# Last layer norm of a transformer block: rows centred by the sum of the attention output, inverse deviation applied in the last sums, residual and bias on VectorE

## What was changed

The mean of the rows now comes from acc alone, since the rows of h have no mean: ScalarE copies each half of acc (into xn, where the copy is overwritten) and accumulates its sum, VectorE turns the two sums into neg_mean, and then writes xn = acc + neg_mean + h. The rows that are transposed are centred but not divided by the deviation. The statistics are taken from xn later, behind the low parts, and the inverse deviation multiplies acc in the result, at the end. The residual h = xn + row_mean + bias moves from GpSimd to VectorE, and so do the low parts of two chunks of W. TensorE transposes the first sequence after two of the units of the second one and not after three, leaves two units behind it, and transposes the second sequence after one half of the first products, four chunks. The load of the square root's table moves behind the high parts of xn.

```diff
--- before.py
+++ after.py
@@ -66,7 +66,7 @@
 NCHUNKS = LB_CHUNK + 2
 LAST_SPLITS = 3
 
-POOL_LOW = (0, 1, FFN_CHUNK + 1, FFN_CHUNK + 3)
+POOL_LOW = (0, 1)
 
 
 
@@ -764,6 +764,7 @@
     bn = sb("bn", [P, 2, 2, 6])
     mv = sb("mv", [P, 2, 2])
     rstd = sb("rstd", [P, 2])
+    row_sum, row_mean, neg_mean = sb("row_sum", [P, BPC, HALVES]), sb("row_mean", [P, BPC]), sb("neg_mean", [P, BPC])
     vh, vl = sb("vh", [P, BPC, D], F32R), sb("vl", [P, BPC, D], F32R)
 
     qT, prob = sb("qT", [P, 2, GQ, TOK]), sb("prob", [P, 2, GQ, SEQ])
@@ -800,7 +801,8 @@
     inv_ready, prob_ready = sem("inv_ready"), sem("prob_ready")
     p_turned, p_hi, p_lo = sem("p_turned"), sem("p_hi"), sem("p_lo")
     attn_ready, o_hi, o_lo = sem("attn_ready"), sem("o_hi"), sem("o_lo")
-    acc_ready, h_added, hb_ready = sem("acc_ready"), sem("h_added"), sem("hb_ready")
+    acc_ready, sum_ready, mean_ready = sem("acc_ready"), sem("sum_ready"), sem("mean_ready")
+    row_mean_ready, hb_ready = sem("row_mean_ready"), sem("hb_ready")
     ffn_ready, res_ready, stored = sem("ffn_ready"), sem("res_ready"), sem("stored")
 
     def emit(block):
@@ -875,16 +877,6 @@
                 if step < NKV - 1:
                     for j in range(1, JQ):
                         sine_part(nxt + j)
-            for i in POOL_LOW[EARLY_SPLITS:]:
-
-                pool.wait_ge(w_hi, i + 1)
-                g.tensor_tensor(wl[:, w_slot(i), :], raw[:, i % NRAW, :], wh[:, w_slot(i), :].bitcast(F32),
-                                ALU.subtract).then_inc(pool_lo, 1)
-            for b in range(BPC):
-
-                pool.wait_ge(bias_in, 16)
-                pool.wait_ge(xn_ready, 2 * b + 2)
-                g.tensor_tensor(h[:, b, :], h[:, b, :], bias[:], ALU.add).then_inc(hb_ready, 1)
 
         @block.tensor
         def _(pe):
@@ -1085,11 +1077,10 @@
                     wo_units(step, units[:2])
 
 
-            wo_units(NKV - 1, [(2, 0), (3, 0)])
-            wo_units(NKV - 1, [(hq, 1) for hq in range(GQ - 1)])
+            wo_units(NKV - 1, [(2, 0), (3, 0), (0, 1), (1, 1)])
             turn_x(2)
-            wo_units(NKV - 1, [(GQ - 1, 1)])
-            ffn((1, 2))
+            wo_units(NKV - 1, [(2, 1), (3, 1)])
+            ffn((1, 0))
 
         @block.scalar
         def _(act):
@@ -1114,8 +1105,18 @@
                 act.wait_ge(var_ready, n + 1)
                 nc.scalar.activation(rstd[:, n % 2:n % 2 + 1], rstd[:, n % 2:n % 2 + 1], ACT.Sqrt).then_inc(std_ready, 1)
 
-            def x_high(n):
-                for i in range(2):
+            def row_sums(b):
+                for half in range(HALVES):
+                    n = b * HALVES + half + 1
+                    if n < BPC * HALVES:
+                        act.wait_ge(acc_ready, n)
+                    else:
+                        act.wait_ge(chunk_used, FFN_CHUNK)
+                    nc.scalar.activation(xn[:, b, half * BANK:(half + 1) * BANK], acc[:, b, half, :], ACT.Copy,
+                                         accum_out=row_sum[:, b, half:half + 1]).then_inc(sum_ready, 1)
+
+            def x_high(n, halves=range(2)):
+                for i in halves:
                     act.wait_ge(x_turned, 2 * (n - BPC) + i + 1)
                     copy(x_slice(xh, n, i), blocks(turned_bank(n, i)), x_hi)
 
@@ -1216,16 +1217,18 @@
                 if step < NKV - 2:
                     for _ in range(GQ):
                         split()
-            load_sqrt()
-            while n_split < FFN_CHUNK + 2:
-                split()
-            deviation(2)
+            row_sums(0)
             split()
             split()
-            x_high(2)
+            x_high(2, [0])
             split()
+            x_high(2, [1])
+            row_sums(1)
+            x_high(3)
+            split()
+            load_sqrt()
+            deviation(2)
             deviation(3)
-            x_high(3)
             while n_split < LB_CHUNK:
                 split()
             lora_high()
@@ -1252,9 +1255,8 @@
             def partial_statistics(n, halves):
                 b = n % 2
                 for i in halves:
-                    if n >= BPC:
-                        dve.wait_ge(h_added, HALVES * (n - BPC) + i + 1)
-                    v.bn_stats(bn[:, b, i, :], h[:, b, i * BANK:(i + 1) * BANK]).then_inc(bn_step, 1)
+                    x = h[:, b] if n < BPC else xn[:, b]
+                    v.bn_stats(bn[:, b, i, :], x[:, i * BANK:(i + 1) * BANK]).then_inc(bn_step, 1)
 
             def aggregate(n):
                 b = n % 2
@@ -1268,18 +1270,26 @@
                 dve.wait_ge(std_ready, n + 1)
                 v.reciprocal(r, r).then_inc(inv_std, 1)
 
-            def normalise(n):
-                b = n % 2
-                r = rstd[:, b:b + 1]
-                inverse_deviation(n)
-                dve.wait_ge(inv_std, n + 1)
-                for i in range(2):
+            def centre(b):
+                dve.wait_ge(sum_ready, HALVES * (b + 1))
+                v.tensor_scalar(neg_mean[:, b:b + 1], row_sum[:, b, 0:1], row_sum[:, b, 1:2], -1.0 / D,
+                                ALU.add, ALU.mult).then_inc(mean_ready, 1)
+                dve.wait_ge(mean_ready, b + 1)
+                for i in range(HALVES):
                     x = slice(i * BANK, (i + 1) * BANK)
-                    v.tensor_scalar(xn[:, b, x], h[:, b, x], mv[:, b, 0:1], r,
-                                    ALU.subtract, ALU.mult).then_inc(xn_ready, 1)
-
-            def x_low(n):
-                for i in range(2):
+                    v.scalar_tensor_tensor(xn[:, b, x], acc[:, b, i, :], neg_mean[:, b:b + 1], h[:, b, x],
+                                           ALU.add, ALU.add).then_inc(xn_ready, 1)
+
+            def residual(b):
+                dve.wait_ge(bias_in, 16)
+                v.tensor_tensor(row_mean[:, b:b + 1], kept.mean[:, b:b + 1], neg_mean[:, b:b + 1],
+                                ALU.subtract).then_inc(row_mean_ready, 1)
+                dve.wait_ge(row_mean_ready, b + 1)
+                v.scalar_tensor_tensor(h[:, b, :], xn[:, b, :], row_mean[:, b:b + 1], bias[:],
+                                       ALU.add, ALU.add).then_inc(hb_ready, 1)
+
+            def x_low(n, halves=range(2)):
+                for i in halves:
                     dve.wait_ge(x_hi, 2 * (n - BPC) + i + 1)
                     low(x_slice(xl, n, i), blocks(turned_bank(n, i)), x_slice(xh, n, i), x_lo)
 
@@ -1340,17 +1350,6 @@
                                                   xah[:, e, :].bitcast(F32), ALU.mult, ALU.subtract)
                 last.then_inc(xa_lo, 1)
 
-            def add_attention(b):
-                for half in range(HALVES):
-                    n = b * HALVES + half + 1
-                    if n < BPC * HALVES:
-                        dve.wait_ge(acc_ready, n)
-                    else:
-                        dve.wait_ge(chunk_used, FFN_CHUNK)
-                    x = h[:, b, half * BANK:(half + 1) * BANK]
-                    v.scalar_tensor_tensor(x, x, kept.mean[:, b:b + 1], acc[:, b, half, :],
-                                           ALU.add, ALU.add).then_inc(h_added, 1)
-
             def result(n, b, cols):
                 if n < BPC * HALVES - 1:
                     dve.wait_ge(ffn_ready, n + 1)
@@ -1358,7 +1357,8 @@
                     dve.wait_ge(chunk_used, NCHUNKS)
                 dve.wait_ge(hb_ready, b + 1)
                 x = h[:, b, cols]
-                v.tensor_tensor(x, x, acc[:, b].rearrange("q z o -> q (z o)")[:, cols], ALU.add).then_inc(res_ready, 1)
+                v.scalar_tensor_tensor(x, acc[:, b].rearrange("q z o -> q (z o)")[:, cols], rstd[:, b:b + 1], x,
+                                       ALU.mult, ALU.add).then_inc(res_ready, 1)
 
             dve.wait_ge(kept.in_const, 48)
             for i in range(EARLY_SPLITS, NSPLIT + 1):
@@ -1428,18 +1428,23 @@
                 if step < NKV - 2:
                     for _ in range(GQ):
                         split()
-            while n_split < FFN_CHUNK + 2:
-                split()
-            add_attention(0)
+            centre(0)
+            split()
+            x_low(2, [0])
+            split()
+            split()
+            x_low(2, [1])
+            centre(1)
+            x_low(3)
             statistics(2)
-            normalise(2)
-            while n_split < FFN_CHUNK + 4:
-                split()
-            x_low(2)
-            add_attention(1)
             statistics(3)
-            normalise(3)
-            x_low(3)
+            split()
+            residual(0)
+            split()
+            residual(1)
+            inverse_deviation(2)
+            inverse_deviation(3)
+            dve.wait_ge(inv_std, 2 * BPC)
             while n_split < LB_CHUNK:
                 split()
             lora_low()
```

## The program it belongs to

```python
h = tok(log_dt, x, B, inv_A_real, A_imag, 1024)       # S4D kernel, rows of 1024
h = h + attn(layernorm(h), wq, wk, wv, wo)            # 32 heads of 128, 8 KV heads
h = h + ffn(layernorm(h), W, bias, A, Bf, coeffs, scales)

def layernorm(x, eps=1e-05):
    return (x - mean(x)) / sqrt(var(x) + eps)         # over the last axis
def ffn(x, W, bias, A, Bf, coeffs, scales):
    out = einsum('bsd,od->bso', x, W) + bias
    xa = einsum('bsd,erd->ebsr', x, A)
    return out + einsum('ebsr,eor,e->bso', xa, Bf, coeffs * scales)
```

## Baseline

| | before |
|---|---|
| time, median of 3 runs | 367.08 us (366.78 to 367.32) |
| profiled execution: own time, and span of its slowest core | 369.98 us, 368.2 us |
| TensorE matmul busy | 344.5 us (94%) |
| VectorE, ScalarE, GpSimd busy | 251.6, 210.7, 87.0 us |
| TensorE share of the chain that ended last | 84% |
| VectorE share of that chain | 11% |
| granted TensorE clock in the last four of 40 slices, slowest core | 0.8 |

### One profiled run, no edit

The page is one execution under the profiler, slowest core; times in us unless marked ns, Lnnn a source line. Parts: engine busy times, 40 slices in busy tenths (PEclk is TensorE's granted clock), DMA queues, the critical chain, the costliest instruction groups (busy, mean ns, idle before and its releaser), DMA issues.

```text
span 368.2 us, 6466 instructions; the slowest of 8 cores (362.0 to 368.2 us)
## 1 busy us (share of the span) xinstructions
PE 344.5 (94%) x2522; PEld 301.5 (82%) x2522; DVE 251.6 (68%) x394; ACT 210.7 (57%) x401; POOL 87.0 (24%) x96
## 2 busy tenths in 40 slices
PE   6797498999999999999999999999999999879996
PEld 6553376889899899899899989989989987658984
DVE  6769864847678658838837847847856867986413
ACT  3666276256677638737828728737755758625310
POOL 1724705000223013013105103203301311362000
PEclk9789599999999999999999999999999999998888
DMA  7950037597535743653663573563473425753003
GB/s 148 298 150 0 16 76 124 126 306 262 183 115 156 213 147 120 212 134 125 194 191 114 174 228 116 159 205 105 162 228 117 147 99 163 220 173 114 2 0 114
DMA packets 20526, 54.64 MB, mean 148 GB/s; under 512 B 6288, under 2 KB 7696, under 8 KB 20368
## 3 DMA queue, kind: packets, MB, share of 16 engines
q1 hardware_dynamic: 20496, 54.23, 49.4%
HBM read 51.08 MB, written 2.10 MB: 144 GB/s over the span
## 4 chain that ended last, share of the span: by engine, by line
PE 84%; DVE 11%; DMA 1%; ACT 1%; issue 1%; SPq 0%; POOL 0%; DVEq 0%
PE acc L897 12%; PE acc L895 12%; PE acc L896 12%; PE proj L897 11%; PE proj L895 11%; PE proj L896 11%; PE score L1012 4%; DVE lt L433 2%; DVE waves L456 2%; PE turn L1021 2%; DMA freqs<-in_freqs 1%; PE pair L704 1%; PE turn L895 1%; PE turn L897 1%; PE res L716 1%; PE turn L896 1%
## 5 line engine op out<-in xcount | busy, mean ns | idle before, releaser
L1240 DVE TENSOR_TENSOR wl<-raw,wh 128x1024 fp32r<-128x1024 f32 x88 | 108.3, 1247 | 22.3 <-ACT wh L1097 22.1
L1097 ACT ACTIVATE wh<-raw 128x1024 fp32r<-128x1024 f32 x90 | 93.3, 1056 | 33.6 <-PE acc L897 20.6
L895 PE MATMUL proj<-xh,wh 128*128 128x256 f32 x336 | 97.2, 289 | 0.0
L897 PE MATMUL proj<-xh,wl 128*128 128x256 f32 x336 | 95.0, 283 | 0.0
L896 PE MATMUL proj<-xl,wh 128*128 128x256 f32 x336 | 94.9, 282 | 0.0
L896 PEld LDWEIGHTS proj<-xl,wh 128*128 128x128 f32 x336 | 63.9, 190 | 0.4
L895 PEld LDWEIGHTS proj<-xh,wh 128*128 128x128 f32 x336 | 63.8, 190 | 0.4
L897 PEld LDWEIGHTS proj<-xh,wl 128*128 128x128 f32 x336 | 63.7, 190 | 0.0
L1146 ACT ACTIVATE prob<-prob,stat 128x128 f32<-128x128 f32 x64 | 25.0, 391 | 53.9 <-DVE stat L1321 53.9
L858 POOL TENSOR_TENSOR rot<-rot,sin_by 128x256 f32<-128x256 f32 x40 | 32.2, 806 | 77.6 <-ACT rot L1140 77.5
L895 PE MATMUL acc<-wh,oh 128*128 128x512 f32 x128 | 50.3, 393 | 0.0
(11 more groups left out here) (202 smaller groups left out, 503.3 us busy)
## 6 DMA issues: line engine op xcount, KB each, us to landing
raw<-in_stream SPq DMA_DIRECT2D x92, 512.0 KB, 4.5
qsc<-qsc SPq DMA_DIRECT2D x4, 256.0 KB, 4.1
h_rows<-hx SPq DMA_DIRECT2D x8, 128.0 KB, 3.4
h<-h_rows SPq DMA_DIRECT2D x8, 128.0 KB, 3.9
out<-h SPq DMA_DIRECT2D x3, 256.0 KB, 2.1
bias<-in_bias SPq DMA_DIRECT2D x1, 512.0 KB, 5.6
steps<-in_steps SPq DMA_DIRECT2D x1, 384.0 KB, 5.2
out<-h SPq DMA_DIRECT2D x2, 128.0 KB, 2.0
```

The lines of the kernel that those rows point to most:

```text
L895: mm(out, wah, bh, start=start, stop=False)
L897: return mm(out, wal, bh, start=False, stop=stop)
L1097: nc.scalar.activation(dst, src, ACT.Copy).then_inc(done, 1)
L1240: v.tensor_tensor(dst, src, hi.bitcast(F32), ALU.subtract).then_inc(done, 1)
```

## Timing with the edit

New time over old: 0.9847, so faster.

The changed kernel takes 361.35 us (361.01 to 362.11, 4 runs) against 367.14 us of the kernel before: 5.8 us less, a ratio of 0.9847 with a 95% interval of 0.9832 to 0.9861. The profiled execution took 362.11 us, with a span of 360.3 us on its slowest core, number 3. Executions in which one die ran at a clearly lower granted clock than the other are left out of all times and ratios, for every kernel alike.

The account below looks back on a forecast made before the run. TensorE was taken to bound the kernel nearly everywhere; 3.1 us of idle time removed less 0.6 us of new waiting gives 2.5 us, plus 0.4 us for the clock: 364.2 us, range 361.2 to 365.9.

Parts of the forecast that it names:

- the chain to the first transposes would fit behind two units of the output projection: Ahead of the first transposes: second sum (0.8 us at most) and centring (1.39 us), 2.4 us, hidden by 2.8 us; no wait.
- two units behind the transposes would cover the high and low part of xn: Ahead of the first feed-forward product: two units (2.8 us) cover both parts where one (1.4 us) did not; no wait.
- The size of the removed wait: TensorE's idle time on the slowest core: 1.3 us before the first transposes, 1.8 us before the first feed-forward product, 3.1 us.
- The 0.6 us of waiting expected ahead of the second transposes: Second sequence: 12 matmuls (2.8 us) of cover, but ScalarE first ends a weight split and a high part; 0.6 us wait.
- The clock: Where idle TensorE time came before a fall of the granted clock, that fall may go; 0.4 us counted, an estimate.
- 0.8 of the clock at the end: The slowest core's lower granted clock at the end of the kernel, which the forecast said may well stay.
- The 6.2 us between two cores: Difference in the cores' spans in the kernel before, noted along with their granted clocks, 0.958 against 0.986.
- the second wait: TensorE's 1.8 us of idle time before the first feed-forward product, for the low part of xn.
- The warned-of other side: Statistics, residuals and two low parts queue on VectorE ahead of splits; TensorE waits 3 us, 367.5 us; slower had chance 0.05.

## Afterwards

### Why the prediction had the right direction and half the size

The kernel was forecast at 364.2 us, in a range of 361.2 to 365.9, and took 361.35, 5.8 us less than before where 2.9 us were forecast. That is 0.15 us inside the fast end of the range, and 1.2 us of it came from a placement of tensors that the forecast did not have: the direction was reasoned, that the time still fell into the range is in part luck.

**Main cause.** TensorE waited at three places around the last layer norm for VectorE, 3.8 us in all. The waits were that long because VectorE's old chain stood beside GpSimd's work (a low part of 1.22 us took 3.41 us there), and the shorter chain to the transposes removed them: from the last transposes of probabilities to the end a core takes 51.1 us instead of 54.9 us, with the clock at full speed in both. The short chain with the later statistics and residual, but with the old order of TensorE and GpSimd's low parts, came to 52.4 us, and the full changed kernel has no wait at all. The rest of the gain is the clock, which no longer falls behind the waits, 0.3% or 1.1 us, and the placement of tensors, 1.2 us in attention, which the change does not touch. 3.8 + 1.1 + 1.2 is 6.1 us against 5.8 measured; the difference is within what the start of the cores scatters, since they reach the first matmul of attention about 3 us apart and the slowest core sets the time.

**That the chain to the first transposes would fit behind two units of the output projection (six matmuls each): right.** 2.4 us against 2.8 were forecast, no wait. The first half was centred 0.8 us before TensorE came to it; the second sum on ScalarE took 0.7 us with the reading of its result, where 0.8 at most was forecast, and the centring 1.41 us for both halves, where 1.39 was forecast.

**That two units behind the transposes would cover the high and low part of xn: right, but not needed.** With one unit there instead of two the changed kernel took 360.97 us and had no wait either. The new order has no gain of its own as long as VectorE has the low parts of the weight chunks.

**The size of the removed wait: too small, 3.1 us for 3.8 us.** The forecast summed two idle times as the profile lists them. These count from the modelled end of a matmul, 0.39 us after its start, while matmuls that wait for nothing start every 0.23 us; and a third wait of 0.2 us was left out. From start to start, less the pace, the three places lost 1.42, 2.01 and 0.35 us.

**The 0.6 us of waiting expected ahead of the second transposes: wrong.** The forecast had ScalarE held by a weight split and a high part before it could sum the second sequence's acc. In the trace of core 3 the last matmul into that acc started at 322.00 us, and ScalarE started the sums at 322.50 us and was through both in 1.26 us; the first centred half was done about 0.2 us before TensorE came to it, and the transposes started at 325.04 us, 0.25 us behind the matmul before them.

**The clock: right in kind, 0.4 us for 1.1 us.** The forecast gave the fall a small weight and thought that 0.8 of the clock at the end might well stay; it did not. The 6.2 us between two cores that it took along with their clocks were only in part the clock's: 2.2 us lay ahead of attention (it began at 97.45 and 99.69 us), 3.9 us behind it (54.9 and 58.8 us). With the idle time of the kernel before filled by matmuls of no use the clock stayed at 1.00 on all eight cores in the profiled execution, where four had fallen to 0.50 for over 3 us and two to 0.81 to the end, and the kernel took 0.3% less. The Trainium skill, page "TensorE: Matmul & The Clock Gate", section "What's actually happening", says that activity releases the gate and idle time closes it. This trace agrees, 0.50 behind the waits and 1.00 without them, but only on four of the eight cores: cores 0 and 4 had the same waits and stayed at 1.00. On the 0.81, the Trainium skill, page "TensorE: Matmul & The Clock Gate", section "Seeing it yourself", describes a peak-current limiter that takes a whole die to 13/16. Here cores 2 and 3 stood at 0.81 from about 331 us to the end and cores 0 and 1 of the same die at 1.00, so, if this is that limiter, the trace differs on its reach.

**Why the waits were there: half seen.** The forecast named the normalising as held up beside GpSimd (2.75 us), but took the low part of xn ahead of the second wait as late for want of cover, and went on to credit the shorter chain. With GpSimd's late work cut to one column and nothing else changed, normalising took 1.00 us, the low part of a weight chunk 1.22 instead of 3.41 us, and the kernel 363.0 us: 1.1% of the 1.5% gain. But that work has to be done. Moved to VectorE under the long chain, in the places that the changed kernel gives it there, it brought a wait of 2.3 us ahead of the second transposes and a gain of 0.4%. With the short chain and the low parts back on GpSimd the kernel took 361.3 us and no operation of VectorE that overlapped them was stretched. The bias addition, which the change also takes from GpSimd, held up nothing: in the kernel before it ran from 324.08 to 327.46 us beside VectorE's low parts of xn and the next sum, which took 1.27 and 1.39 us, as without it. So the contention made the old chain expensive, and the short chain removed its effect in two ways: it has no operation on SBUF data alone between the sums and the transposes, and it leaves VectorE room for the work that was on GpSimd.

The Trainium skill, page "SBUF — State Buffer", section "Who interferes with whom", says that VectorE meets GpSimd at a shared port pair when it reads two SBUF inputs or runs in a two-port mode, and not with one SBUF input otherwise. The traces agree, though they do not show the mode: 1.22 us became 3.41 us for a subtraction of two SBUF tensors and 1.00 us became 2.75 us for a scaling of an SBUF tensor, while subtractions and sums with one operand in PSUM kept 0.69 and 1.41 us beside GpSimd.

**The attention stretch: not in the forecast at all.** Three new small tensors moved all later ones (by 96 bytes, if tensors start at multiples of 32), and attention took 208.4 instead of 209.7 us. With these tensors declared last, the changed kernel took 362.7 us and attention 209.6 us. With an unused tensor of 32 bytes in their place, the kernel before got slower, attention 210.7 us. Why an address costs or gives TensorE time is not settled: the time lies in the projection matmuls of attention, 840 of which took 106.4 us in the changed kernel and 107.7 us before on core 0, averaging 279 to 286 ns and 282 to 289 ns on the slowest cores.

**The warned-of other side did not come.** The forecast's strongest way to be wrong was that TensorE waits 3 us for weight chunks whose low parts queue behind the new work on VectorE, with 367.5 us (its own sum gives 367.2). The statistics, residuals and extra low parts queue on VectorE behind the low parts of xn, and no chunk came late: TensorE shows no wait behind 300 us.

Also open is what brings the 0.81: it was in the profiled execution of the kernel before, behind the same waits. In four of ten executions of that kernel on another chip two neighbouring cores had mean clocks as low (0.957 to 0.967), and it took 369.2 to 369.9 us there; in no execution of the changed kernel was a core's mean clock under 0.970. That the waits bring it too is likely and not shown.

### What to carry to other kernels

Before you shorten a chain, look whether its operations are stretched by a neighbour: compare the same operation alone and beside GpSimd, and give the operations on SBUF data alone to the time in which GpSimd is quiet, or let them read one operand from PSUM. Count idle time of a pipelined engine from start to start, and look at the granted clock behind each wait: one that is removed may give back more than its length. When a change declares new tensors, time it once with them declared last, or the placement will be taken for the change.

### What the runs showed of the hardware that was not expected

- Placement: 32 bytes more ahead of the later tensors lengthened the attention stretch from 209.7 to 210.7 us, the three small tensors shortened it to 208.4 us, on all eight cores alike, with the same instructions; the projection matmuls hold all of the difference (840 of them: 107.7, 108.7 and 106.4 us).
- GpSimd beside VectorE: 1.00 us became 2.75 us and 1.22 us became 3.41 us for VectorE operations on SBUF data; with one operand in PSUM nothing changed (0.69 and 1.41 us). It goes the other way too: GpSimd's low part took 2.4 us alone and 3.10 us when VectorE's subtraction of two SBUF tensors had begun first.
- The lower clock behind short waits: two waits of 1.4 and 2.0 us, 2.3 us apart, were followed by 0.50 on four of eight cores, and again on four with the 32 bytes more; one of 2.3 us on three of eight; filled with matmuls of no use, on none.
